# Strip 0's partial row sums taken along in pads, and the last tile's mean subtracted apart from the scaling

### What does this kernel compute?

```python
def _layernorm(x, axis=-1, eps=1e-05):
    m = jnp.mean(x, axis=axis, keepdims=True)
    v = jnp.var(x, axis=axis, keepdims=True)
    return (x - m) / jnp.sqrt(v + eps)

def adjacent_mat(adj):
    adj = adj + jnp.eye(adj.shape[0], dtype=adj.dtype)
    deg = jnp.sum(adj, axis=1)
    dinv = jnp.where(deg > 0, deg ** (-0.5), 0.0).astype(adj.dtype)
    return dinv[:, None] * adj * dinv[None, :]

def reference(x, adj):
    s = adjacent_mat((adj + adj.T) * 0.5)
    y = (adj @ s) @ x
    return _layernorm(x + y, axis=-1)
```

### What was edited?

Strip 0's first three partial sums went to a small tile `sums`; one VectorE operation added them and wrote the result to a pad column behind the strip, which the fourth piece's sum then took along. Now the first two sums go straight to the two pad columns behind the strip in the ring, and the third to the pad column behind the transposed strip (zeroed before); the fourth piece is two columns wider than the strip instead of one, so that its sum adds all three. The adding operation and its semaphore are gone, and the memset of the pad of `AT` covers two columns for each strip instead of one. At the end, VectorE's part of the last tile was one operation, (x - mean) * rstd, which waited for the root; now one operation subtracts the mean without waiting for the root, and a second one multiplies by it.

```diff
-        sums = sb("sums", [P, 3])
...
-            nc.vector.memset(AT[:, :, N:N + 1], 0.0).then_inc(zeroed, 1)
+            nc.vector.memset(AT[:, :, N:NP], 0.0).then_inc(zeroed, 1)
...
                 for c, (c0, c1) in enumerate(chunks(d)):
-                    if c1 < N:
-                        total = sums[:, c:c + 1] if d == 0 else ring_strip(d, p, N, N + 1)
+                    if d == 0 and c == 2:
+                        dve.wait_ge(zeroed, 1)
+                        total = AT[:, 0, N:N + 1]
+                    elif c1 < N:
+                        total = ring_strip(d, p, N + c, N + c + 1)
                     else:
                         total = deg[:p, k:k + 1]
-                        c1 = N + 1
+                        c1 = N + 2 if d == 0 else N + 1
                         dve.wait_ge(s_done, s_count(d) - 1)
-                        if d == 0:
-
-                            nc.vector.tensor_scalar(ring_strip(0, P, N, N + 1), sums[:, 0:1], sums[:, 1:2],
-                                                    sums[:, 2:3], ALU.add, ALU.add).then_inc(pad_done, 1)
-                            dve.wait_ge(pad_done, 1)
-                            dve.wait_ge(zeroed, 1)
...
             dve.wait_ge(right_done, 1)
+            nc.vector.tensor_scalar(xs[:, e, 0:DA], xs[:, e, 0:DA], mean, None, ALU.subtract).then_inc(centred, 1)
+            dve.wait_ge(centred, 1)
             dve.wait_ge(rstd_done, NT)
-            nc.vector.tensor_scalar(xs[:, e, 0:DA], xs[:, e, 0:DA], mean, rstd[:, z % 2:z % 2 + 1],
-                                    ALU.subtract, ALU.mult).then_inc(ln_done, 1)
+            nc.vector.tensor_scalar(xs[:, e, 0:DA], xs[:, e, 0:DA], rstd[:, z % 2:z % 2 + 1], None,
+                                    ALU.mult).then_inc(ln_done, 1)
```

More of the change, by code:

```diff
@@ L175, in gcn_residual_layernorm_kernel @@
         s_done = sem("s_done")
-        pad_done = sem("pad_done")
         mask_done = sem("mask_done")
@@ L216, in gcn_residual_layernorm_kernel @@
         minus_done = sem("minus_done")
+        centred = sem("centred")
         right_done = sem("right_done")
```

### What did one profiled run look like?

The page is one execution under the profiler, slowest core; times in us unless marked ns, Lnnn a source line. Parts: engine busy times, 40 slices in busy tenths (PEclk is TensorE's granted clock), DMA queues, the critical chain, the costliest instruction groups (busy, mean ns, idle before and its releaser), DMA issues.

```text
span 171.2 us, 2314 instructions
## 1 busy us (share of the span) xinstructions
PE 165.1 (96%) x849; PEld 145.0 (85%) x849; DVE 106.2 (62%) x208; ACT 53.2 (31%) x76; POOL 23.5 (14%) x42
## 2 busy tenths in 40 slices
PE   6999999999999999999999999999999999999990
PEld 6988888888888888999988888889999988888880
DVE  6798996978998239285146178455312347677542
ACT  2144444434442339282137221111132311110002
POOL 2213431432441000000000011010000001211101
PEclk9999999999999999999999999999999999999999
DMA  5999999999982900003002004311210001441111
GB/s 158 400 413 412 406 407 411 409 244 289 413 235 60 298 0 0 4 13 84 0 0 59 16 0 123 123 61 65 68 56 0 0 4 61 123 123 61 61 65 63
DMA packets 9276, 24.77 MB, mean 145 GB/s; under 512 B 1302, under 2 KB 1814, under 8 KB 9264
## 3 DMA queue, kind: packets, MB, share of 16 engines
q1 hardware_dynamic: 8832, 24.03, 41.1%
q10 hardware_dynamic: 432, 0.58, 1.0%
HBM read 20.32 MB, written 2.88 MB: 136 GB/s over the span
## 4 chain that ended last, share of the span: by engine, by line
PE 96%; DVE 1%; POOL 0%; issue 0%; ACT 0%; POOLq 0%; ACTq 0%
PE bank L766 12%; PE bank L768 12%; PE bank L767 12%; PE bank L829 10%; PE bank L838 10%; PE bank L833 10%; PE bank L779 7%; PE bank L777 7%; PE bank L778 7%; PE bank L763 4%; PE bank L773 2%; PE bank L772 2%; PE bank L789 2%; PE bank L784 1%; PE bank L783 1%
## 5 line engine op out<-in xcount | busy, mean ns | idle before, releaser
L483 ACT ACTIVATE w_hi<-AT 128x640 fp32r<-128x640 f32 (+1 forms) x21 | 15.5, 742 | 42.8 <-PE bank L768 30.9
L766 PE MATMUL bank<-u_hi,w_hi 128*128 128x512 f32 (+1 forms) x65 | 25.3, 389 | 0.0
L768 PE MATMUL bank<-u_hi,w_lo 128*128 128x512 f32 (+1 forms) x65 | 25.1, 386 | 0.0
L767 PE MATMUL bank<-u_lo,w_hi 128*128 128x512 f32 (+1 forms) x65 | 25.1, 386 | 0.0
L637 DVE TENSOR_TENSOR w_lo<-AT,w_hi 128x640 fp32r<-128x640 f32 (+1 forms) x21 | 17.2, 823 | 10.2 <-ACT w_hi L483 10.1
L396 POOL TENSOR_TENSOR rstd<-mv,mhalf 128x1 f32<-128x1 f32 x11 | 6.0, 550 | 109.6 <-DVE mv L657 109.6
L829 PE MATMUL bank<-v_hi,w_hi 128*128 128x512 f32 x72 | 17.9, 391 | 0.0
L838 PE MATMUL bank<-v_hi,w_lo 128*128 128x512 f32 x72 | 17.8, 389 | 0.0
L833 PE MATMUL bank<-v_lo,w_hi 128*128 128x512 f32 x72 | 17.8, 389 | 0.0
L833 PEld LDWEIGHTS bank<-v_lo,w_hi 128*128 128x128 f32 x72 | 13.5, 188 | 2.8
L838 PEld LDWEIGHTS bank<-v_hi,w_lo 128*128 128x128 f32 x72 | 13.5, 188 | 2.9
(11 more groups left out here) (94 smaller groups left out, 292.3 us busy)
## 6 DMA issues: line engine op xcount, KB each, us to landing
AT<-in_adjt SPq DMA_DIRECT2D x9, 677.0 KB, 16.8
xs<-in_x SPq DMA_DIRECT2D x21, 256.0 KB, 4.4
ring_early<-in_adj SPq DMA_DIRECT2D x7, 677.0 KB, 17.2
out<-xs SPq DMA_DIRECT2D x11, 256.0 KB, 2.0
ring_own<-in_adj SPq DMA_DIRECT2D x2, 677.0 KB, 11.3
ring_own<-in_adj SPq DMA_DIRECT2D x2, 256.0 KB, 3.9
t_hi<-t_hi SPq DMA_DIRECT2D x2, 253.9 KB
ring_own<-in_adj SPq DMA_DIRECT2D x1, 338.5 KB
```

The lines of the kernel that those rows point to most:

```text
L483: nc.scalar.activation(at_part(w_hi, n), at_source(n), ACT.Copy).then_inc(h_hi_done, 1)
L766: nc.tensor.matmul(dst, hi, v_high, start=first, stop=False)
L767: nc.tensor.matmul(dst, hi, v_low, start=False, stop=False)
L768: return nc.tensor.matmul(dst, lo, v_high, start=False, stop=last)
```

### What were the times without the change?

| | |
|---|---|
| time, median of 3 runs | 173.48 us (173.0 to 173.49) |
| the profiled execution: its time, its span | 172.96 us, 171.2 us |
| TensorE products, busy | 165.1 us, 96% of the span |
| VectorE, busy | 106.2 us, 62% |
| ScalarE, busy | 53.2 us, 31% |
| GpSimd, busy | 23.5 us, 14% |
| mean granted clock of TensorE | 0.998 of full speed |

### What was expected?

TensorE, busy 96% of the span, was taken to bound the kernel; 0.05 us at the start plus 0.02 us at the end gave about 0.07 us, 173.4 us. It predicted 173.35 us, range 172.85 to 173.8.

### Faster or slower?

New time over old: 1.0025, so close to no change.

| | before | after |
|---|---|---|
| time, median | 173.03 us (15 runs, 172.85 to 173.52) | 173.63 us (15 runs, 173.2 to 173.98) |
| ratio of the times | | 1.0025, 95% interval 1.0013 to 1.0036 |
| the profiled execution: time, span | 172.96 us, 171.2 us | 173.78 us, 172.0 us |
| TensorE products, busy | 165.1 us | 165.5 us |

The change makes the kernel slower by a quarter of a per cent, 0.43 us (0.0025 x 173.03). The two medians lie 0.60 us apart; what follows goes by the ratio, whose interval is 0.22 to 0.62 us. The forecast was 0.07 us the other way.

What follows compares the result with a forecast made beforehand.

Steps and rivals of the forecast that it cites:

- the sum: Whole kernel: gains of 0.05 us at the start and 0.02 us at the end, about 0.07 us faster.
- the forecast's last line: Whole kernel: predicted 173.35 us, range 172.85 to 173.8; faster 0.1, within 0.3% 0.84, slower 0.06.
- the term for the end: Last tile: subtraction fits into VectorE's 0.55 us root wait; multiplication perhaps 0.46 us again; ScalarE's end limits gain to 0.02 us.
- The two gains: Strip 0's sums at the start, 0.05 us, and the last tile at the end, 0.02 us.
- the stated way to slower: Last tile: VectorE's subtraction disturbs GpSimd's root, 0.55 to 0.96 us, time 173.9 us; chance of slower 0.06.
- The start wins almost nothing, since the warm-up limits.: Strip 0: VectorE saves 0.3 us, but TensorE is still in its 28 warm-up passes; gain 0.05 us.
- the term of 0.05 us: Start: second piece of w_hi may delay TensorE's stream; first eight products took 1.86 us, later eights 1.81.
- the premise that the warm-up's length is unchanged: Start: TensorE's 28 warm-up passes last as long as before and lead straight into the first real products.
- The end wins 0.02 us, since ScalarE ends at the same time.: Last tile: ScalarE ends at 168.69, VectorE at 168.71, so a faster multiplication wins only 0.02 us.
- The strongest way to slower is that the subtraction disturbs the root.: Last tile: VectorE's work slows GpSimd's root from 0.55 to 0.96 us, time 173.9 us; chance of slower 0.06.
- the forecast's rival: Last tile: root slowed from 0.55 to 0.96 us by VectorE's subtraction, time 173.9 us; chance of slower 0.06.

Runs made afterwards that it cites:

- the start alone: Changed kernel with the old single fused operation at the end, so only strip 0's sums differ from the kernel before: 173.51 us against 173.28 us, ratio 1.0016.

### Why was the prediction wrong?

The prediction said: TensorE's stream sets the end, the shorter path at the start is hidden behind TensorE's warm-up, the end gains 0.02 us, so 0.07 us faster in all, and within 0.3% with a chance of 0.84. Measured was 0.25% slower, 0.43 us, and 0.30%, 0.52 us, in a second set of runs. That the first lies within 0.3% is luck: what decided the time was not in the forecast at all. It is luck too that 173.63 us lies inside the range of 172.85 to 173.8 us: the sum started from 173.48 us, the median of three runs, where fifteen gave 173.03. The sum gives 173.41 us; the 173.35 us of the forecast's last line is 0.06 us lower without a reason given.

**The main cause is where VectorE's instructions lie in its stream, not what they do.** In the changed kernel the last multiplication starts 0.45 us after the root that it waits for, although ScalarE follows the same root after 0.09 us; in two traces of two executions 0.40 us of that is idle time before the same instruction, with nothing left to wait for. With two instructions more in the stream, waits long satisfied at a place where VectorE idles, and no other edit, the multiplication follows the root by 0.1 us, the stretch from the last statistics to the store's issue falls from 2.21 to 1.92 us, and the ratio to the kernel before falls from 1.0030 (1.0017 to 1.0042) to 1.0004 (0.9996 to 1.0013). One length of the stream and one place for the waits were tried. That the pause belongs to the point at which the engine's stream goes over to newly loaded instructions is suggested, not shown: the last small transfer of instructions (8 KB) starts 0.7 to 0.8 us after the late instruction's start in both traces of the changed kernel, and ahead of the store where there is no visible pause. In all five of those traces it starts 0.70 to 0.74 us after VectorE's last aggregation of statistics, an instruction that waits some 0.4 us for the statistics anyhow, so that a pause there would not be seen.

The Trainium skill, page "Runtime: NRT & Kernel Launch", section "Instruction fetch mechanics", says that an engine's instructions are refilled in blocks and that the cost of crossing a block's edge is mostly hidden. In the kernel before no such gap can be seen at the end, where the last operation follows the root by 0.11 us. If the pause is the crossing of such an edge, which no run here shows, 0.40 us of it were not hidden at the end of the changed kernel.

**The step that failed** is the term for the end: behind the root there was to be only a multiplication of the same length. This takes for granted that the multiplication starts behind the root as the one operation did before, after 0.11 us, and more generally that removing or adding an instruction costs or gains only its own duration. The wait in between was put at nothing; it measured 0.45 us, 0.40 us of it idle. The two gains were about right, the stated way to slower was not:

- *The start wins almost nothing, since the warm-up limits.* Right in its outcome. VectorE itself won little: its fourth piece waited 0.19 to 0.42 us for the load of the transposed strip, and started between 6.93 and 7.16 us in four traces with the new start, between 6.84 and 7.09 us in four with the old one. The first eight products took 1.83 and 1.85 us in two traces with the new start and 1.85 or 1.86 with the old one: the term of 0.05 us was at most 0.03. But the premise that the warm-up's length is unchanged was too strong: its last 28 passes took 3.77 us in the trace before, 3.90 to 3.98 us in five others and 3.29 us in two, one with the old start and one with the new. In the latter, the changed kernel with two instructions more, TensorE waited 0.3 us for the first strip's high part (`w_hi`).
- *The end wins 0.02 us, since ScalarE ends at the same time.* Right where the pause does not fall on the multiplication: with the end's change alone the stretch from the last statistics to the store's issue was 1.92 us, as before, and the ratio 0.9994 (0.9978 to 1.0009).
- *The strongest way to slower is that the subtraction disturbs the root.* Wrong. The root took 0.57 us beside the subtraction against 0.55 us, 0.02 us more, where the forecast's rival had 0.41 us. The slower end that came had another cause.

**What of the 0.43 to 0.52 us is accounted for.** The pause is 0.29 us of it (2.21 less 1.92): the multiplication starts 0.34 us later behind the root than the fused operation did (0.45 against 0.11), and is 0.06 us shorter. The remaining 0.14 to 0.23 us is smaller than the intervals allow to place. The work of the new start may have a small part in it: with that work and two idle instructions more, the ratio is 1.0004, 0.07 us, with an interval up to 1.0013, 0.22 us. Between the second trace of the changed kernel and the trace before, the spans differ by 0.6 us: 0.29 us is the pause, 0.1 us the store, and 0.17 us a later start of the last statistics (167.01 against 166.84), which two kernels with the old start have nearly whole (166.99 and 166.96). With the start alone the kernel was slower too, 1.0016 (1.0006 to 1.0026), although its pause lies behind the last operation; there the store took 2.6 us from issue to landing, and 2.1 us in one trace of the changed kernel, with the small transfer of instructions between its issue and its landing, against 2.0 us where that transfer had come before. In the other trace of the changed kernel it was 2.0 us as well. Whether that transfer delays the store is left open; no run separates it.

**The late load in the first trace appears without the change too.** There strip 1 landed late and TensorE's load of weights waited 0.6 us for a low part. The second trace of the changed kernel has 0.2 us of that, the changed kernel with two instructions more has 0.4 us at a ratio of 1.0004, and the kernel before with one unrelated subtraction added at the end has 0.5 us in a 172.96 us execution. It comes and goes from execution to execution; the last statistics started at 167.36, 167.01 and 167.01 us with both halves of the change in, and at 166.84 to 166.99 us with the old start.

### What carries over to other kernels?

When a change moves the time by a few tenths of a microsecond, do not add up only the operations: look in the trace after for an engine that is idle with all its waits over ("issue" in the chain), and test it by adding a few satisfied waits to that engine's stream at a place where it idles. If the gap moves or goes away, the cost was the place of the instruction, and the change itself may be free. Here the waits brought the changed kernel back to the time of before (1.0004), not below it. A first trace of a change can also show two slow things of which only one belongs to it, so a second trace of the same kernel is worth its time.

### What was not expected of the hardware?

- VectorE paused for 0.40 us between two instructions with nothing to wait for that the profile shows, and the same two instructions followed each other in 0.05 us when the stream ahead of them was two instructions longer (168.39 to 168.79 us, against 168.39 to 168.44).
- A subtraction of 352 columns from SBUF to SBUF ran on VectorE beside GpSimd's root, which works on one column: both overlapped, the one at its full pace (0.40 or 0.41 us with the root, 0.40 without), the other 0.02 us longer. The Trainium skill, page "SBUF — State Buffer", section "Who interferes with whom", says that an operation of VectorE of this kind, where it runs in a mode with two ports, contends with GpSimd for a shared pair of ports, and that the second one blocks fully. No such block shows here, though the subtraction lay wholly inside the root's 0.57 us. The profile does not name the mode; an operation of this kind took 0.46 us on 352 columns and 0.55 us on 512, about 0.5 ns more a column, against about 1.05 ns for the addition of two tensors (0.42 us on 256, 0.69 us on 512).
- The operation with one scalar and one arithmetic step took 0.40 us where the one with two of each took 0.46 us on the same 352 columns.
